# Two batch tiles in place of one behind a shorter tail, and loads of 12 chunks in place of 16

### What does this kernel compute?

```python
m = (x0 > 0).astype(W.dtype)
s = m @ W
q = m @ jnp.sum(W * W, axis=-1)
return 0.5 * (jnp.sum(s * s, axis=-1) - q)
```

### What does the change do?

The tail has 13 chunks in place of 21. Its last two batch tiles come apart in place of one, so the trunk has six tiles. The main part is loaded in six loads of 12 chunks in place of four of 16. The trunk and the last tiles have four loads each; only the first load of the trunk still has masks of two pairs at once. The last two tiles are summed over their parts in one instruction and closed by one product each.

```diff
--- before.py
+++ after.py
@@ -25,20 +25,22 @@
 
 ALIGN = 128
 CHUNKS = 97
-TAIL = 21
+TAIL = 13
 MAIN = CHUNKS - TAIL
 LEFT_ROWS = (64, 32)
 LEFT = sum(BATCH * rows // P for rows in LEFT_ROWS)
 ALL_CHUNKS = CHUNKS + len(LEFT_ROWS)
-TRUNK_TILES = TILES - 1
+LAST_TILES = 2
+LAST = LAST_TILES * P
+TRUNK_TILES = TILES - LAST_TILES
 TRUNK = TRUNK_TILES * P
 
 
 
 PLAIN_LOADS = [4, 8]
 PLAIN = sum(PLAIN_LOADS)
-HALF = 16
-TURNS = 2
+HALF = 12
+TURNS = 3
 
 PAIR = 2
 RING = 2
@@ -48,11 +50,12 @@
 PAIRS = MAIN // PAIR
 
 
-TRUNK_LOADS = [8, 6, 4, 2, 1]
+
+TRUNK_LOADS = [6, 4, 2, 1]
 TRUNK_PAIRS = TAIL // PAIR
 
-QUADS_TO = 2
-LAST_LOADS = [10, 6, 4, 1]
+QUADS_TO = 1
+LAST_LOADS = [6, 4, 2, 1]
 
 
 def build(nc: bass.Bass, x: bass.AP, out: bass.AP):
@@ -83,15 +86,15 @@
         w = x_plain[:, W_AT:LEFT_AT].bitcast(F32).rearrange("p (c f) -> p c f", f=FACTORS)
 
         x_trunk = x_plain[:, 0:TAIL * TRUNK // 2].bitcast(BF16)
-        x_last = sb("x_last", [P, TAIL * P], BF16)
-        mask_last = sb("mask_last", [P, TAIL * P], BF16)
+        x_last = sb("x_last", [P, TAIL * LAST], BF16)
+        mask_last = sb("mask_last", [P, TAIL * LAST], BF16)
         wq_rest = sb("wq_rest", [P, ALL_CHUNKS, COLS], F32)
 
         wq = sb("wq", [P, ALL_CHUNKS, COLS], F32)
         w_sq = sb("w_sq", [P, ALL_CHUNKS, FACTORS], F32)
         wq_parts = sb("wq_parts", [P, ALL_CHUNKS, PARTS, COLS], BF16)
         sums = sb("sums", [P, TILES, COLS], F32)
-        halves = sb("halves", [P, FACTORS], F32)
+        halves = sb("halves", [P, LAST_TILES, FACTORS], F32)
         y = sb("y", [P, TILES], F32)
 
         acc = ctx.enter_context(nc.psum_tensor("acc", [P, TILES, 512], F32))
@@ -111,7 +114,7 @@
         out_stored = sem("out_stored")
 
         PREP_STEPS = 6
-        CLOSE_STEPS = 5
+        CLOSE_STEPS = 4 + LAST_TILES
 
 
         def load_plain(sp):
@@ -156,8 +159,8 @@
                     c += k
                 c = 0
                 for n, k in enumerate(LAST_LOADS):
-                    at = X_AT + MAIN * BATCH + TAIL * TRUNK + c * P
-                    pool.dma_start(x_last[:, c * P:(c + k) * P], x[:, at:at + k * P]).then_inc(last_loaded[n], 16)
+                    at = X_AT + MAIN * BATCH + TAIL * TRUNK + c * LAST
+                    pool.dma_start(x_last[:, c * LAST:(c + k) * LAST], x[:, at:at + k * LAST]).then_inc(last_loaded[n], 16)
                     c += k
 
             @block.vector
@@ -230,7 +233,7 @@
                 def last_mask(n):
                     c, k = sum(LAST_LOADS[:n]), LAST_LOADS[n]
                     dve.wait_ge(last_loaded[n], 16)
-                    make_mask(mask_last[:, c * P:(c + k) * P], x_last[:, c * P:(c + k) * P]).then_inc(last_ready, 1)
+                    make_mask(mask_last[:, c * LAST:(c + k) * LAST], x_last[:, c * LAST:(c + k) * LAST]).then_inc(last_ready, 1)
 
                 def add_parts(j, k):
                     return nc.vector.tensor_reduce(
@@ -253,12 +256,14 @@
                                         ALU.add).then_inc(close_done, 1)
 
                 dve.wait_ge(acc_done, 2)
-                add_parts(TRUNK_TILES, 1).then_inc(close_done, 1)
+                add_parts(TRUNK_TILES, LAST_TILES).then_inc(close_done, 1)
                 dve.wait_ge(close_done, 4)
-                last = sums[:, TRUNK_TILES, 0:FACTORS]
-                nc.vector.tensor_tensor_reduce(out=halves[:, :], in0=last, in1=last, scale=0.5,
-                                               scalar=sums[:, TRUNK_TILES, FACTORS:COLS], op0=ALU.mult, op1=ALU.add,
-                                               accum_out=y[:, TRUNK_TILES:TILES]).then_inc(close_done, 1)
+                for j in range(LAST_TILES):
+                    last = sums[:, TRUNK_TILES + j, 0:FACTORS]
+                    nc.vector.tensor_tensor_reduce(out=halves[:, j, :], in0=last, in1=last, scale=0.5,
+                                                   scalar=sums[:, TRUNK_TILES + j, FACTORS:COLS], op0=ALU.mult,
+                                                   op1=ALU.add, accum_out=y[:, TRUNK_TILES + j:TRUNK_TILES + j + 1]
+                                                   ).then_inc(close_done, 1)
 
             @block.tensor
             def _(pe):
@@ -301,8 +306,10 @@
                 for n, k in enumerate(LAST_LOADS):
                     pe.wait_ge(last_ready, n + 1)
                     for _ in range(k):
-                        last = product(TRUNK_TILES, mask_last[:, c * P:(c + 1) * P], weights_of(MAIN + c),
-                                       stop=c == TAIL - 1)
+                        for j in range(LAST_TILES):
+                            at = c * LAST + j * P
+                            last = product(TRUNK_TILES + j, mask_last[:, at:at + P], weights_of(MAIN + c),
+                                           stop=c == TAIL - 1)
                         c += 1
                 last.then_inc(acc_done, 1)
 
@@ -321,7 +328,7 @@
     laid = []
     tail = [rows[:, 0:MAIN, :].reshape(P, MAIN * BATCH)]
     tail.append(rows[:, MAIN:CHUNKS, 0:TRUNK].reshape(P, TAIL * TRUNK))
-    tail.append(rows[:, MAIN:CHUNKS, TRUNK:BATCH].reshape(P, TAIL * P))
+    tail.append(rows[:, MAIN:CHUNKS, TRUNK:BATCH].reshape(P, TAIL * LAST))
     w_laid = [W[0:whole].reshape(P, CHUNKS, factors)]
     at = whole
     for n in LEFT_ROWS:
```

### What does the profiler show before the change?

The page is one execution under the profiler, slowest core; times in us unless marked ns, Lnnn a source line. Parts: engine busy times, 40 slices in busy tenths (PEclk is TensorE's granted clock), DMA queues, the critical chain, the costliest instruction groups (busy, mean ns, idle before and its releaser), DMA issues.

```text
span 126.2 us, 2054 instructions
## 1 busy us (share of the span) xinstructions
PE 39.4 (31%) x812; PEld 35.2 (28%) x812; DVE 49.2 (39%) x60; POOL 8.9 (7%) x18
## 2 busy tenths in 40 slices
PE   0000000150045971000783000684000594447553
PEld 0000000040044861000773000574000483446441
DVE  0005999800646670001680000762000665423553
POOL 0005400000000001000008800000000000000000
PEclk9999999999999998555555555555555559555555
DMA  4999995998977997997797799799779998999990
GB/s 131 425 491 436 395 332 166 332 291 208 332 166 166 280 218 166 197 301 166 166 332 166 166 301 197 166 208 291 166 166 239 218 218 185 218 215 208 208 198 5
DMA packets 2304, 29.78 MB, mean 236 GB/s; under 512 B 512, under 2 KB 896, under 8 KB 1280
## 3 DMA queue, kind: packets, MB, share of 16 engines
q0 software_dynamic: 1872, 22.28, 83.3%
q1 hardware_dynamic: 432, 7.50, 14.3%
HBM read 52.06 MB, written 0.00 MB: 413 GB/s over the span
## 4 chain that ended last, share of the span: by engine, by line
DMA 84%; DVE 5%; PE 5%; POOL 2%; issue 2%; another core or an unknown queue 1%; DVEq 0%
DMA x_plain<-x_dram 47%; DMA x_half<-x_dram 38%; PE acc L266 5%; DVE masks_all L186 3%; POOL x_half L148 1%; DVE mask_last L186 1%; POOL x_plain L154 1%; DVE sums L236 1%; DVE sums L246 0%; DVE halves L259 0%; DVEq L186 0%; DVEq L204 0%; DVEq L223 0%; DVEq L130 0%
## 5 line engine op out<-in xcount | busy, mean ns | idle before, releaser
L266 PE MATMUL acc<-wq_parts,masks_all 128*128 (+2 forms) x791 | 37.9, 219 | 83.3 <-DVE masks_all L186 83.0
L266 PEld LDWEIGHTS acc<-wq_parts,masks_all 128*128 128x128 bf16 (+2 forms) x791 | 34.2, 118 | 86.9 <-issue 86.7
L186 DVE TENSOR_SCALAR masks_all<-x_half 128x2048 bf16 x32 | 21.9, 694 | 44.3 <-DMA x_half<-x_dram 37.1
L186 DVE TENSOR_SCALAR masks_all<-x_plain 128x1792 bf16<-128x1792 bf16 (+4 forms) x11 | 13.3, 1217 | 17.6 <-DMA x_plain<-x_dram 12.9
L148 POOL DMA_DIRECT2D x_half<-x_dram x4 | 2.3, 566 | 62.8 <-DVE masks_all L186 52.3
L171 DVE SCALAR_TENSOR_TENSOR w_sq<-x_plain 128x1584 f32<-128x1584 f32 x1 | 1.8, 1808 | 10.7 <-DMA x_plain<-x_dram 10.7
L154 POOL DMA_DIRECT2D x_plain<-x_dram x5 | 2.7, 556 | 0.0
L160 POOL DMA_DIRECT2D x_last<-x_dram x4 | 2.2, 592 | 0.0
L183 DVE TENSOR_TENSOR wq_parts<-wq_rest,wq_parts 128x1683 bf16<-128x1683 f32 x1 | 1.9, 1917 | 0.0
L179 DVE TENSOR_TENSOR wq_rest<-wq,wq_parts 128x1683 f32<-128x1683 f32 x1 | 1.9, 1911 | 0.0
L266 PE MATMUL acc<-wq_parts,mask_last 128*128 128x51 bf16 x21 | 1.5, 222 | 1.5 <-DVE mask_last L186 1.3
(11 more groups left out here) (5 smaller groups left out, 0.5 us busy)
## 6 DMA issues: line engine op xcount, KB each, us to landing
x_half<-x_dram POOLq DMA_DIRECT2D x4, 4096.0 KB, 31.2
x_plain<-x_dram SPq DMA_DIRECT2D x1, 4096.0 KB, 31.3
x_plain<-x_dram SPq DMA_DIRECT2D x1, 3224.0 KB, 10.0
x_plain<-x_dram POOLq DMA_DIRECT2D x1, 1792.0 KB, 39.1
x_plain<-x_dram POOLq DMA_DIRECT2D x1, 1344.0 KB, 45.0
x_plain<-x_dram POOLq DMA_DIRECT2D x1, 896.0 KB, 48.8
x_plain<-x_dram POOLq DMA_DIRECT2D x1, 448.0 KB, 50.4
x_last<-x_dram POOLq DMA_DIRECT2D x1, 320.0 KB, 52.0
```

Of the source, the lines that this page charges most:

```text
L186: return nc.vector.tensor_scalar(dst, src, 0.0, None, ALU.is_gt)
L266: return nc.tensor.matmul(acc[:, j, 0:PARTS * COLS], mask, weights, start=start, stop=stop, skip_group_check=True)
```

### How fast was the old version?

| | |
|---|---|
| median of 3 runs | 127.4 us (127.38 to 127.41) |
| the profiled execution, its own time | 127.51 us |
| span of the profile | 126.2 us |
| PE / PEld / DVE / POOL busy | 31% / 28% / 39% / 7% |
| HBM read | 52.06 MB, 413 GB/s over the span |
| the chain that ended last | DMA 84%, DVE 5%, PE 5%, POOL 2% |

### Faster or slower?

The kernel needs nearly the same time, 0.22% more.

The changed kernel takes 127.70 us (median of 11 runs, 127.62 to 127.91); the kernel before took 127.42 us beside it (median of 11, 127.38 to 127.57). The ratio is 1.0022, with a 95% interval of 1.0013 to 1.0031, so it is slower by 0.17 to 0.40 us. The profiled execution took 127.70 us, its span is 126.4 us (126.2 before).

The account below looks back on a forecast made before the run. The prediction took the stream of input loads to bound the kernel, with all added time behind the last load. 127.4 + 0.05 + 0.05 + 0.25 = 127.75 us, less a little pipelining: 127.7 us, range 127.4 to 127.95.

Parts of the forecast that it names:

- The stream of loads sets the pace, and other sizes of loads change nothing: Input loads, first half to end: 1.21 us a chunk throughout, so large or small loads lose nothing other sizes could regain.
- the prediction's pace: Input loads after half 3 of the kernel before, landed at 98.21 us: 1.21 us a chunk.
- A buffer comes free some 4 us before the running load ends, so the stream has no gap: Loads of 12 chunks: the first reuse's lead of 12.30 us shrinks to some 4 us; no gap, no cost.
- The last mask ends as before, one more matmul adds 0.05 us: Behind the last load: its mask ends at about 123.84 us as before; one more matmul costs about 0.05 us.
- The earlier end of the trunk only gives slack: Trunk, before the last tiles: ending earlier only gives slack; no time is added to the sum.
- The sum over parts takes 0.05 us more: Close, behind the last load: the sum has 34 outputs in place of 17, 0.05 us more.
- The second product adds 0.25 us: Close: the product with its accumulator is issued twice; one occupies 124.47 to 124.72 us, so the second adds 0.25 us.
- its opposite case: Strongest way to end not slower: second product starts 0.17 us after the first, last loads land 0.1 us sooner; 127.5 us.
- the sum of 127.75 us: Whole kernel: 127.4 us plus 0.05 for the matmul, 0.05 for the sum over parts, 0.25 for the second product.
- the prediction's last step: After the sum of 127.75 us: pipelining may take a little, giving 127.7 us.

### Why was the prediction right?

The prediction was 127.7 us, and the changed kernel takes 127.70 us. The main cause is the close of two tiles in place of one, behind the last load. From the start of the last sum to the issue of the store the changed kernel takes 0.73 us, the kernel before 0.52 us: 0.21 us of the 0.28 us by which the median rose, a rise known to within 0.17 to 0.40 us. A second product added alone to the kernel before, with nothing else changed, raised it from 127.49 to 127.72 us and its mean span by 0.18 us.

That the forecast met the median to the hundredth is in part luck. With the 0.21 us that the close measured, 127.4 us would have become 127.6 us; the 0.07 us of the rise that the close does not account for lie within the interval, and no run places them.

- **The stream of loads sets the pace, and other sizes of loads change nothing.** Right. At 1.21 us a chunk half 5, the last load of 12 chunks, should land at 107.89 us and did at 107.91 us; the last load but one landed at 123.31 us, where the prediction's pace gives 123.3 us.
- **A buffer comes free some 4 us before the running load ends, so the stream has no gap.** No gap, right; the size was off: VectorE waited 7.43 us for the second load of 12 chunks (half 1). The estimate had the 8 plain chunks landing when they did before, 31.3 us after their issue; they landed after 28.5 us, and the masks up to there came 2.8 us sooner.
- **The last mask ends as before, one more matmul adds 0.05 us.** The mask, right (123.88 us against 123.84 us); the matmul cannot be seen: the last sum starts at 124.20 us against 124.23 us, 0.32 us behind that mask against 0.39 us. TensorE's granted clock from 123.8 to 124.3 us was 0.92 here, mostly the upper of its two levels (2.4 GHz), and 0.50 before, the lower (1.2 GHz). With the second product left out it was 0.50 too, and the sum came 0.37 us behind the mask, so at the lower level the further matmul does not show either.
- **The earlier end of the trunk only gives slack.** Right, but the slack is thin: the close of the trunk ended at 121.26 us, and the first mask of the last tiles then waited 0.15 us for its load.
- **The sum over parts takes 0.05 us more.** Right: 264 ns against 210.
- **The second product adds 0.25 us.** Mis-sized. The prediction took the time that one product occupies, with the read of its accumulator, and allowed only for a little pipelining. The second product began with that read, 0.16 us after the first, both in the changed kernel (124.50, 124.66 us) and where it was added to the kernel before (124.45, 124.61 us). The prediction had named this overlap, but only in its opposite case, beside loads that land 0.1 us sooner, which they did not.

So the store was issued 0.18 us later, not 0.35 us; the sum of 127.75 us was a little high, as the prediction's last step allowed.

One test did not come out in the time. Without the second product the changed kernel took 127.76 us, no less than with it. It also set the outputs to zero at the start. Its span was 0.15 us shorter than that of the changed kernel with the same zeroing, which differed by that product alone (126.26 against 126.42 us), but the part of the execution outside the span was 0.22 us longer (1.51 against 1.29 us). What lengthened it is open.

The short tail needs the second tile. With one last tile behind it the kernel took 127.99 us: the close of the trunk held VectorE until the first loads of the last tile had landed, and the masks ran from 123.19 us on without a wait. Whether two last tiles need the short tail is not shown: behind the old tail the kernel took 128.30 us, but there one of the sixteen parts of a load landed 0.63 us after the others. The change avoids the late close of the trunk, but it starts from a kernel whose stream had nothing to give, and keeps the longer close.

### What carries over to other kernels?

Where a stream of loads sets the pace to its last byte, only what lies behind that byte counts: add up the instructions from there to the store. The price of one more instruction in a row on one engine is the distance between two starts, here 0.16 us, not the time that the first one occupies, here 0.25 us. For differences of a few tenths of a microsecond look at the span and at the rest of the execution apart, since an edit can move either.

### What did the runs show that was not expected?

The part of the execution outside the span was 1.31 us in the mean of 21 runs of the kernel before, each within 1.25 to 1.37 us, but 1.51 us with one product fewer at the end and 1.59 us with one last tile and the short tail. In the profiled runs of those two a transfer of the instruction queue came at 127.4 and 127.8 us, of the changed kernel at 126.8 us and of the kernel before at 126.2 us. With two last tiles behind the old tail it came at 121.7 us, among the last loads, and one part of a load landed 0.63 us after the others; with the product done twice it came at 123.0 us and no load was late. What such a transfer costs was not tried. The Trainium skill, "Runtime: NRT & Kernel Launch", section "Instruction fetch mechanics", says that a sequencer fetches its next page while it executes the current one and that this is mostly hidden; no run here shows whether it was hidden at the end.

Two loads in flight on two queues did not share by a fixed rate. The second plain load, 8 chunks, lands here in the kernel before and the changed one (KB, us from issue to landing):

```profile
x_plain<-x_dram SPq DMA_DIRECT2D x1, 4096.0 KB, 31.3
```

```profile
x_plain<-x_dram SPq DMA_DIRECT2D x1, 4096.0 KB, 28.5
```

From the end of the first load to the first mask that needs the second one it was 21.8 us before (10.71 to 32.53 us) and 18.8 us after (10.91 to 29.72 us). At 1.21 us a chunk these are 18.0 and 15.5 chunks, so by this estimate 10.0 and 7.5 chunks of the first load of 16 or 12 chunks went beside the 8 plain ones: three quarters, as that load's rows are three quarters as long. The packets say the same: one packet is one row, and in either trace 80 packets of that load had started when the last of the 128 plain ones ended. The Trainium skill, "DMA: Bandwidth & Descriptors", section "Queues, rings and completion order", says that a DMA engine switches between its queues after a whole packet; the trace agrees with a turn that is counted in rows rather than bytes, with 31.3 and 28.5 us.
